# Half of the last stage's products as three products of rounded operands

**Profiler page.** How to read it: one execution, slowest core, us unless ns; L and a number is a source line. 1 busy time by engine, 2 the same in 40 slices (tenths; PEclk the granted TensorE clock), 3 DMA queues, 4 the chain that set the end, 5 groups by cost and what they waited for, 6 DMA issues and landing times.

```text
span 505.4 us, 4876 instructions
## 1 busy us (share of the span) xinstructions
PE 448.7 (89%) x1560; PEld 276.6 (55%) x1560; DVE 407.1 (81%) x802; ACT 218.8 (43%) x334; POOL 185.2 (37%) x86
## 2 busy tenths in 40 slices
PE   2998980799987299999999999999859999999996
PEld 2544540584546177777777777776634444444442
DVE  5999339515965899999999999999999977767673
ACT  3004450242267767777777777777541010100100
POOL 1157000000000398788888888878630000000000
PEclk9999996569997689999999999999979999999999
DMA  8920000000000464444444447776348888989821
GB/s 251 393 100 31 1 1 1 0 1 0 1 1 0 147 162 192 167 186 188 168 181 194 167 177 276 269 278 242 133 175 274 289 314 268 297 290 299 301 68 42
DMA packets 29820, 82.44 MB, mean 163 GB/s; under 512 B 3043, under 2 KB 11875, under 8 KB 29028
## 3 DMA queue, kind: packets, MB, share of 16 engines
q1 hardware_dynamic: 25154, 79.64, 44.0%
q10 hardware_dynamic: 4642, 2.51, 1.7%
HBM read 44.39 MB, written 35.65 MB: 158 GB/s over the span
## 4 chain that ended last, share of the span: by engine, by line
PE 82%; DVE 10%; POOL 3%; issue 2%; ACT 2%; DMA 2%; ACTq 0%; DVEq 0%; POOLq 0%
PE keys_ps L1319 22%; PE wide_ps L1259 13%; PE wide_ps L1261 11%; PE wide_ps L1260 11%; PE keys_ps L1194 5%; PE keys_ps L1117 3%; PE keys_ps L1094 3%; PE wide_ps L1172 2%; PE wide_ps L1094 2%; POOL h2lo L447 2%; DMA wmod_sb<-in_wmod 2%; PE keys_ps L1159 1%; DVE energy L739 1%; DVE top L738 1%; DVE xf L707 1%
## 5 line engine op out<-in xcount | busy, mean ns | idle before, releaser
L458 POOL TENSOR_TENSOR held<-silu,gate 128x1024 f32<-128x1024 f32 x64 | 153.7, 2403 | 35.8 <-ACT gate L596 34.7
L1319 PE MATMUL keys_ps<-hid,wdown_sb 128*128 128x512 f32 x256 | 113.6, 601 | 5.4 <-DVE hid L1037 5.4
L1037 DVE TENSOR_TENSOR hid<-back,gated 128x1024 f32<-128x1024 f32 x64 | 78.0, 1224 | 24.9 <-PE keys_ps L1319 24.1
L593 ACT ACTIVATE silu<-wide_ps,cols_sb 128x1024 f32<-128x1024 f32 x64 | 71.6, 1119 | 33.4 <-PE wide_ps L1261 32.3
L1319 PEld LDWEIGHTS keys_ps<-hid,wdown_sb 128*128 128x128 f32 x256 | 48.5, 193 | 64.0 <-issue 61.8
L596 ACT ACTIVATE gate<-wide_ps,cols_sb 128x1024 f32<-128x1024 f32 x64 | 71.6, 1119 | 16.6 <-PE wide_ps L1261 16.6
L1259 PE MATMUL wide_ps<-h2hi,wup_hi 128*128 128x512 f32 x128 | 57.4, 448 | 5.5 <-POOL h2lo L447 4.9
L447 POOL TENSOR_TENSOR h2lo<-h2t,h2hi 128x512 fp32r<-128x512 f32 x8 | 10.0, 1289 | 124.6 <-ACT h2hi L583 124.6
L1259 PE MATMUL wide_ps<-h2hi,wgate_hi 128*128 128x512 f32 x128 | 51.0, 398 | 0.0
L1261 PE MATMUL wide_ps<-h2lo,wup_hi 128*128 128x512 f32 x128 | 50.9, 397 | 0.0
L1260 PE MATMUL wide_ps<-h2hi,wgate_lo 128*128 128x512 f32 x128 | 50.6, 396 | 0.0
(11 more groups left out here) (215 smaller groups left out, 651.6 us busy)
## 6 DMA issues: line engine op xcount, KB each, us to landing
spill<-held SPq DMA_DIRECT2D x64, 512.0 KB, 2.6
back<-spill SPq DMA_DIRECT2D x64, 512.0 KB, 4.4
x_sb<-in_x SPq DMA_DIRECT2D x8, 256.0 KB, 6.9
tabf_sb<-in_tabf SPq DMA_DIRECT2D x4, 512.0 KB, 8.4
tabi_sb<-in_tabi SPq DMA_DIRECT2D x1, 2048.0 KB, 10.5
gated<-probt SPq DMA_DIRECT2D x4, 512.0 KB, 7.8
out_y<-res ACTq DMA_DIRECT2D x16, 128.0 KB, 2.5
w_raw<-in_wup SPq DMA_DIRECT2D x1, 1024.0 KB, 11.6
```

What stands on the lines that cost most here:

```text
L458: nc.gpsimd.tensor_tensor(held[:, q % RING].rearrange("p s c -> p (s c)"), silu[:, q % 2], gate[:, q % 2], ALU.mult).then_inc(pair_made, 1)
L593: nc.scalar.activation(silu[:, q % 2], wide_ps[0][:, :], ACT.Silu, bias=cols_sb[:, V_UP + k:V_UP + k + 1]).then_inc(silu_ready, 1)
L1037: v.tensor_tensor(hid[:, q % RING].rearrange("p s c -> p (s c)"), back[:, q % BACK].rearrange("p s c -> p (s c)"), gated[:, 2 * CH * n:2 * ...
L1319: last = mm(into[s], wdown_sb[:, k], hid[:, q % RING, s], start=(k == 0), stop=(k == KT - 1))
```

**Timings so far.**

- median of 3 runs: 508.77 us (508.28 to 510.06)
- profiled execution, own time: 507.24 us
- its span in the profile: 505.4 us
- PE busy: 448.7 us (89%)
- DVE busy: 407.1 us (81%)
- ACT busy: 218.8 us (43%)
- POOL busy: 185.2 us (37%)
- chain that ended last: PE 82%, DVE 10%, POOL 3%

**Reference program.**

```python
router_scores = softmax(xt @ Wr + br)
fs = _grouped_routing_scores(router_scores)      # masked scores over their sum
up = einsum('td,edh->teh', xt, Wup) + bup
gate = einsum('td,edh->teh', xt, Wgate) + bgate
h = silu(up) * gate * fs[:, :, None]
out = einsum('teh,ehd->td', h, Wdown) + fs @ bdown
x = x + gb * out
```

**Patch.** Of the 64 units, 31 (the odd ones from 3 on) become three products of rounded operands. VectorE writes them to `parted`, ScalarE rounds them to `hid_hi`, GpSimd forms the rest `hid_lo`. The odd tiles of `wdown` are rounded likewise, once, at the start of the up and gate stage. There are now two buffers each of `whole`, `parted`, `hid_hi` and `hid_lo` in place of the ring of four. From the third unit on VectorE reads the masked scores from PSUM, where ScalarE has copied them; the output transposes use other PSUM banks.

```diff
+WHOLE = tuple(q for q in range(UNITS) if q % 2 == 0 or q == 1)
+SPLIT = tuple(q for q in range(UNITS) if q not in WHOLE)
...
 # GpSimd
+            pool.wait_ge(wdown_high, 1)
+            nc.gpsimd.tensor_tensor(wdown_lo[:, :, :], odd_down, wdown_hi[:, :, :].bitcast(F32),
+                                    ALU.subtract).then_inc(wdown_low, 1)
             for q in range(UNITS):
...
+            pool.wait_ge(gate_mm, UNITS)
+            for j, q in enumerate(SPLIT):
+                pool.wait_ge(high_made, j + 1)
+                if j >= 2:
+                    pool.wait_ge(down_mm, SPLIT[j - 2] + 1)
+                nc.gpsimd.tensor_tensor(hid_lo[:, j % 2], parted[:, j % 2], hid_hi[:, j % 2].bitcast(F32),
+                                        ALU.subtract).then_inc(low_made, 1)
 # ScalarE, between h2hi and the first silu
+            act.wait_ge(h2_lo, NCH)
+            act.wait_ge(ld_down, 16)
+            nc.scalar.activation(wdown_hi[:, :, :], odd_down, ACT.Copy).then_inc(wdown_high, 1)
...
 # ScalarE, last stage
+            def into_psum(c):
+                act.wait_ge(kept_ready, c + 1)
+                nc.scalar.copy(bank[4 + c % 4], gated[:, CH * c:CH * (c + 1)]).then_inc(gated_ps, 1)
...
+            def round_high(j):
+                act.wait_ge(hid_ready, SPLIT[j] + 1)
+                if j >= 2:
+                    act.wait_ge(down_mm, SPLIT[j - 2] + 1)
+                nc.scalar.activation(hid_hi[:, j % 2], parted[:, j % 2], ACT.Copy).then_inc(high_made, 1)
+            into_psum(0)
+            into_psum(1)
+            keep_high(0)
+            keep_high(1)
+            for q in range(2, UNITS):
+                n, k = q // KT, q % KT
+                if n == 0 and k % 2 == 0 and k // 2 + 1 < NCH:
+                    keep_high(k // 2 + 1)
+                if n == 0 and k in (4, 6):
+                    into_psum(k // 2)
+                if n >= 1 and k == 4:
+                    evict(n - 1, 0)
+                    evict(n - 1, 1)
...
+                if q in SPLIT:
+                    round_high(SPLIT.index(q))
+                if n >= 1 and k == 15:
+                    store(n - 1)
 # VectorE
-                    if q >= RING:
-                        dve.wait_ge(down_mm, q - RING + 1)
-                    v.tensor_tensor(hid[:, q % RING].rearrange("p s c -> p (s c)"),
-                                    back[:, q % BACK].rearrange("p s c -> p (s c)"),
-                                    gated[:, 2 * CH * n:2 * CH * (n + 1)], ALU.mult).then_inc(hid_ready, 1)
+                    if q in WHOLE:
+                        j = WHOLE.index(q)
+                        to = whole[:, j % 2]
+                        if j >= 2:
+                            dve.wait_ge(down_mm, WHOLE[j - 2] + 1)
+                    else:
+                        j = SPLIT.index(q)
+                        to = parted[:, j % 2]
+                        if j >= 2:
+                            dve.wait_ge(low_made, j - 1)
+                    factor = gated[:, 2 * CH * n:2 * CH * (n + 1)]
+                    if q >= 2:
+                        dve.wait_ge(gated_ps, 2 * n + 2)
+                        factor = wide_ps[n % 2][:, :]
+                    v.tensor_tensor(to.rearrange("p s c -> p (s c)"), back[:, q % BACK].rearrange("p s c -> p (s c)"),
+                                    factor, ALU.mult).then_inc(hid_ready, 1)
 # TensorE
-                    for s in range(2):
-                        last = mm(into[s], wdown_sb[:, k], hid[:, q % RING, s], start=(k == 0), stop=(k == KT - 1))
+                    if q in WHOLE:
+                        j = WHOLE.index(q)
+                        pe.wait_ge(hid_ready, q + 1)
+                        for s in range(2):
+                            last = mm(into[s], wdown_sb[:, k], whole[:, j % 2, s], start=(k == 0), stop=False)
+                    else:
+                        j = SPLIT.index(q)
+                        pe.wait_ge(low_made, j + 1)
+                        for s in range(2):
+                            hi, lo = hid_hi[:, j % 2, s], hid_lo[:, j % 2, s]
+                            mm(into[s], wdown_hi[:, k // 2], hi, start=False, stop=False)
+                            mm(into[s], wdown_lo[:, k // 2], hi, start=False, stop=False)
+                            last = mm(into[s], wdown_hi[:, k // 2], lo, start=False, stop=(k == KT - 1))
                     last.then_inc(down_mm, 1)
```

More of the change, by code:

```diff
@@ L206, in build @@
         back = put(stage(r_tabi_freq), "back", [P, BACK, 2, CH])
-        hid = put(stage(r_table), "hid", [P, RING, 2, CH])
+        s = stage(r_table)
+        whole = put(s, "whole", [P, 2, 2, CH])
+        parted = put(s, "parted", [P, 2, 2, CH])
+        s = stage(r_yf)
+        hid_hi = put(s, "hid_hi", [P, 2, 2, CH], F32R)
+        hid_lo = put(s, "hid_lo", [P, 2, 2, CH], F32R)
         outt = put(stage(r_xn), "outt", [P, 2, CH])
         s = stage(r_fold)
-        s[0] += 4 * HT
+        wdown_hi = put(s, "wdown_hi", [P, KT // 2, D], F32R)
+        wdown_lo = put(s, "wdown_lo", [P, KT // 2, D], F32R)
         res = put(s, "res", [P, 2, TPC, D])
@@ L347, in build @@
         stored = [sem(f"stored{i}") for i in range(2)]
+        gated_ps = sem("gated_ps")
+        high_made = sem("high_made")
+        low_made = sem("low_made")
+        wdown_high = sem("wdown_high")
+        wdown_low = sem("wdown_low")
         den_rows = sem("den_rows")
+        den_read = sem("den_read")
         den_kept = sem("den_kept")
@@ L367, in batch @@
             return view[:, L * b:L * (b + 1)].rearrange("p (c a q) -> p c a q", a=AH, q=P)[:, :, g, :]
+        odd_down = wdown_sb[:, :, :].rearrange("p (k o) d -> p k o d", o=2)[:, :, 1, :]
         logit_bank = (bank[6], bank[2], bank[3], bank[6])
@@ L606, in _, with keep_high, evict, store @@
             act.wait_ge(gate_mm, UNITS)
-            for n in range(NCH):
-                act.wait_ge(kept_ready, n + 1)
-                nc.scalar.activation(kept[:, CH * n:CH * (n + 1)], gated[:, CH * n:CH * (n + 1)],
+            act.wait_ge(silu_ready, UNITS)
+            act.wait_ge(gate_kept, UNITS)
+            act.wait_ge(put_off[0], 16 * (UNITS // RING))
+            ov = out.rearrange("b (c j p) d -> (b c) p j d", j=TPC, p=P)
+            def keep_high(c):
+                act.wait_ge(kept_ready, c + 1)
+                nc.scalar.activation(kept[:, CH * c:CH * (c + 1)], gated[:, CH * c:CH * (c + 1)],
                                      ACT.Copy).then_inc(kept_hi_ready, 1)
-            ov = out.rearrange("b (c j p) d -> (b c) p j d", j=TPC, p=P)
-            act.wait_ge(put_off[0], 16 * (UNITS // RING))
-            for n in range(NPAIR):
+            def into_psum(c):
+                act.wait_ge(kept_ready, c + 1)
+                nc.scalar.copy(bank[4 + c % 4], gated[:, CH * c:CH * (c + 1)]).then_inc(gated_ps, 1)
+            def evict(n, s):
                 act.wait_ge(down_mm, KT * (n + 1))
[L616 to L620, removed]
+                if n >= 1:
+                    act.wait_ge(turned, 2 * (n - 1) + s + 1)
+                nc.scalar.activation(outt[:, s], bank[2 * (n % 2) + s], ACT.Copy,
+                                     scale=gb_chunk[:, 2 * n + s:2 * n + s + 1]).then_inc(out_ready, 1)
+            def store(n):
                 for s in range(2):
@@ L624, in _ @@
                         act.dma_start(ov[2 * n + s][:, j:j + 2, :], res[:, s, j:j + 2]).then_inc(stored[s], 16)
+            def round_high(j):
[16 more added lines that the diff above has]
+                    evict(n - 1, 1)
+                if n == 1 and k == 14:
+                    act.wait_ge(den_read, 1)
+                    into_psum(4)
+                    into_psum(5)
+                if n == 2 and k == 8:
+                    act.wait_ge(hid_ready, 2 * KT)
+                    into_psum(6)
+                    into_psum(7)
+                if q in SPLIT:
+                    round_high(SPLIT.index(q))
+                if n >= 1 and k == 15:
+                    store(n - 1)
+            evict(NPAIR - 1, 0)
+            store(NPAIR - 1)
         @block.vector
@@ L1023, in results @@
                     t = (2 * n + s) * TPC + j
-                    v.scalar_tensor_tensor(out=res[:, s, j, :], in0=bank[6 + s][:, P * j:P * (j + 1)],
+                    v.scalar_tensor_tensor(out=res[:, s, j, :], in0=bank[2 * (n % 2) + s][:, P * j:P * (j + 1)],
                                            scalar=rden[:, j, 2 * n + s:2 * n + s + 1], in1=xt[:, t, :],
@@ L1032, in hidden @@
                     dve.wait_ge(fetched[q % BACK], 16 * (q // BACK + 1))
-                    if q >= RING:
-                        dve.wait_ge(down_mm, q - RING + 1)
-                    if q == KT:
-                        dve.wait_ge(kept_ready, NCH)
-                    v.tensor_tensor(hid[:, q % RING].rearrange("p s c -> p (s c)"),
-                                    back[:, q % BACK].rearrange("p s c -> p (s c)"),
```

(18 more changed lines are left out.)

**Outcome.** The edit cost 1.7% of the run time.

The changed kernel took 518.08 us (median of 4 runs, 517.0 to 518.82) against 509.39 us before in the same comparison: a ratio of 1.0171, 95% interval 1.0143 to 1.0199, or 8.7 us slower.

The account below looks back on a forecast made before the run. The prediction took TensorE to bound the last stage, with 9.6 us to save if nothing else waited. Its sum was 508.8 + 5.4 (start) + 3.7 (first pair) - 3.6 (later pairs) = 514.3 us, range 507.5 to 520.

Parts of the forecast that it names:

- The late start: Start of up and gate stage: ScalarE rounds before the first silu, TensorE resumes about 5.4 us late, all reaching the end.
- perhaps a microsecond: Start of up and gate stage: possible extra time at the lower clock, named beside the 5.4 us but not summed.
- none of it would be made up: Up and gate stage: the chain of waits runs through TensorE, so all 5.4 us of delay arrive at the end.
- The first pair of chunks: Last stage: a rounding (1.1) and GpSimd subtraction (2.4) delay TensorE's unit by 3.7 us; VectorE, full, can't win it back.
- The later pairs: Last stage, three later pairs of chunks: 1.2 us each left of the saving, -3.6 us in all.
- a loop of product, rounding, subtraction and two buffers: Last stage: VectorE may start a whole product only four units behind TensorE, making 9.5 us for six units.
- The hand-overs in that loop: Last stage, two-buffer loop: 0.5 us added to the products, rounding, subtraction and matmuls.
- VectorE's result work: Last stage: with ScalarE's evictions it now delays the two-buffer loop; no separate size given.

**Why the prediction was right in direction and too low.**

**The main cause.** The change made the kernel 8.7 us slower chiefly because the rounding of `wdown` was put ahead of the first eviction of the up and gate stage. With that rounding moved to the end of the stage alone, the kernel took 510.12 us instead of 518.08. The second cause is in the last stage, where GpSimd's subtraction holds up VectorE's masking of the scores: with the masking's first operand in PSUM instead, the kernel took 512.68 us. With both put right it took 505.2 us, 0.7% less than before. The cheaper matmuls did bring 7.5 us; they were outweighed.

**The late start: right mechanism, too small.** The prediction said that ScalarE would wait for the eighth `h2lo`, round, load its table, and let TensorE resume 5.4 us late. TensorE resumed at 186.33 instead of 180.51, 5.6 us late once the 0.2 us by which the whole stage began later are taken off. The table load of 1.28 us, hidden under TensorE's first matmuls before, came after the rounding. The Trainium skill, "ScalarE: Activation LUTs", section "What ACT_TABLE_LOAD costs", gives about 1,283 ns for the load, which the trace bears out, and a drain of 1,380 ns on top; here the rounding ended at 183.85, the load ran from 183.86 to 185.14 and the first silu began at 185.16, so no such drain shows. The mis-sized term is the lower clock, named as "perhaps a microsecond" and then left out of the sum. TensorE had idled for 5.4 us, and the next unit ran wholly at a granted clock of 0.51 (1.2 GHz), 5.2 us instead of 2.9. Of the 7.9 us that these make, 0.6 is given back at once, since TensorE had waited 0.59 us for a silu two units on in the kernel before and waits there no more. In all this stage grew from 203.3 to 210.6 us, 7.3 us. That none of it would be made up was right: with this part alone added to the kernel before, the stage grew by 7.5 us. The first nine units of the last stage then took 1.5 us more as well, since TensorE's clock rose 6.0 us into that stage instead of 3.0, which the prediction did not have; why it rose later is open. In the changed kernel these 1.5 us are nearly hidden in the wait for the first subtraction.

**The first pair of chunks: the step that failed.** The prediction had the first split unit (one of the 31 formed as six matmuls of rounded operands) 3.7 us late and nothing beyond that lag. With the masking's operand in PSUM and the rounding of `wdown` moved, the first nine units of the last stage indeed take 4.0 us more (21.4 against 17.3 us), though in part for another reason: TensorE waits 3.3 us for the first subtraction, its clock falls meanwhile, which costs about 1.4 us, and three cheaper units save 0.9. In the changed kernel the nine units took 7.1 us more, and the following sixteen lost 2.7 besides. The prediction costed each VectorE instruction by its length in the trace of before, where GpSimd was idle in the last stage. It overlooked that the masking reads two operands from SBUF while GpSimd now subtracts beside it. Four maskings went from 0.75 to about 2.2 us, each ending some 0.5 us after GpSimd's subtraction, and since the next product, its rounding and its subtraction follow on it, two units took 5.2 us instead of 3.7. The Trainium skill, "SBUF — State Buffer", section "SBUF: two separate sides", states this rule: a VectorE instruction with two SBUF inputs and a GpSimd instruction that reads SBUF exclude each other for the whole instruction. The traces agree: the products, with the scores in PSUM, stayed at 1.21 us beside GpSimd, and the masking did so too (0.75 us) once one operand lay in PSUM.

**The later pairs: sized too low.** The prediction had a loop of product, rounding, subtraction and two buffers at 9.5 us for six units (which is 1.58 each, not the 1.59 that it gives), with 1.2 us left per pass (one pair of chunks, 16 units) and 3.6 in all. In the later passes TensorE set the pace nearly without gaps: two units took about 3.1 us (1.72 + 1.40). A whole pass went from 30.1 to 28.0 us, a gain of 2.1, so about 6.3 for the three later pairs instead of 3.6. From the end of the first nine units to the end of the kernel, seven units of the first pair included, the gain was 7.5 us once the masking was no longer held. The hand-overs in that loop were sized too high: with the masking's operand in PSUM, the way from the start of a product to the end of its subtraction took 4.76 us (394.87 to 399.63), against 4.7 for the three instructions alone and the 0.5 of hand-overs that the prediction added. VectorE's result work, feared as a delay, left a single gap per pass (0.17 us ahead of the split unit at 504.36).

**The sum.** Forecast were +5.4 for the start, +3.7 for the first pair and -3.6 for the later ones, or +5.5 us. The spans give +7.3 for the start, +4.2 for the first nine units of the last stage and +5.6 for the held maskings, -7.5 for the rest, and 0.2 ahead of it all: +9.8 us of span, +8.7 by the medians. The missed hold (5.6) and the late start (1.9 more than forecast) were partly cancelled by a gain in the later units twice as large as forecast (3.9 more). That 514.3 came as near to 518.1 as it did is in part luck.

**What to carry to other kernels.**

Here a one-time preparation cost almost nothing where the engine that does it had slack (at the end of the stage), and its full latency, plus TensorE's time at the lower clock, where it stood in front of the first eviction of a stage. Before GpSimd work is added beside VectorE, list every VectorE instruction of the stretch that reads two operands from SBUF, not only the frequent one, since a rare one inside a two-buffer chain delays the whole chain. When a change gives 31 units a cheaper matmul, check as well what it costs until the first of them comes through: here, with both faults put right, 4.0 of 7.5 us, of which about 1.4 were a clock that fell while TensorE waited.

**What the runs showed of the hardware.**

- VectorE's masking of a 128x512 tile with both operands in SBUF is recorded as 2.17 to 2.24 us when GpSimd's subtraction runs beside it, 0.75 us alone, and 0.75 us beside GpSimd with one operand in PSUM. The delay is inside the recorded length, not in idle time before it. GpSimd's own subtractions stayed between 2.35 and 2.42 us throughout.
- After 5.4 us without a matmul in the up and gate stage of the changed kernel TensorE ran the next 12 matmuls at 1.2 GHz, 0.43 us apart, and the following ones at 2.4 GHz, 0.23 apart. With the rounding moved and the masking's operand in PSUM, the clock also fell in a wait of 3.3 us in the last stage; in the changed kernel it did not fall in one of 2.15 us there.
- The same 36 matmuls, after the same 5.41 us without one, took 17.19 us in one execution and 18.66 in another: the clock rose 3.0 us into the first and 6.0 us into the second.
- In one profiled execution, with instructions that all six kernels share, the program reached the up and gate stage 6 us later than in the kernel before (178.7 instead of 172.6). Comparing from a common event inside the span removes this.
